# Attention A in a two-layer block on eight cores: queries by tile, one early load of constants, and another order of the stages

## The edit

The unit matrix, a 128x128 causal mask and the two strip columns come in one early load. Tile 1's window mask is made on chip from the causal mask, by VectorE. The q projection is done for tile 0 and tile 1 apart. Tile 0's second scores stand between the two groups of tile 1's maxima. PSUM banks, waits and the order of stage splits follow; tile 1's normalisation comes after tile 0's LayerNorm instead of before its last stage, and block B's first transpose stands ahead of tile 1's last one of attention A. Block B is otherwise as it was, with its causal mask read from the new layout.

```diff
-CONSTS, NCONST = layout(("ident", P), ("mask_b", 3 * P), ("cos", T), ("sin", T), ("before", E * E))
-MASKS_A, NMASKS_A = layout(("mask_a", 3 * P), ("strip", 2))
+CONSTS, NCONST = layout(("ident", P), ("causal", P), ("strip", 2), ("mask_b1", 2 * P), ("cos", T), ("sin", T),
+                        ("before", E * E))
+NEARLY = CONSTS["strip"][1]
 
...
         q_bank_a = [t_bank, o_bank]
-        m_bank_a = [s_bank[0], s_bank[1], y_bank[0], y_bank[1], t_bank, o_bank, qk_bank, s_bank[0], s_bank[1], y_bank[0], t_bank,
-                    o_bank]
-        e_bank_a = [y_bank[1], qk_bank, s_bank[0], s_bank[1], y_bank[0], t_bank, y_bank[1], qk_bank, s_bank[0], s_bank[1], o_bank,
-                    y_bank[0]]
-        max_bank_a = [y_bank[1], o_bank]
-        token_bank_a, head_bank_a, y_bank_a = [t_bank, s_bank[0]], [y_bank[1], s_bank[1]], [qk_bank, y_bank[0]]
+
+
+        m_bank_a = [s_bank[0], s_bank[1], y_bank[0], y_bank[1], qk_bank, s_bank[0], s_bank[1], y_bank[0], qk_bank, s_bank[0],
+                    s_bank[1], y_bank[0]]
+        e_bank_a = [v_bank, t_bank, o_bank, y_bank[1], t_bank, y_bank[1], s_bank[0], s_bank[1], y_bank[0], o_bank, t_bank,
+                    y_bank[1]]
+        max_bank_a = [y_bank[1], y_bank[0]]
+        token_bank_a, head_bank_a, y_bank_a = [o_bank, s_bank[0]], [o_bank, s_bank[1]], [qk_bank, y_bank[0]]
...
-        ident, mask_b = const("ident"), const("mask_b")
+        ident, causal = const("ident"), const("causal")
+        mask_b = [causal, const("mask_b1")]
...
@@ -447,8 +445,7 @@
             @block.scalar
             def _(act):
                 act.dma_start(arena[:, w_a0:w_a0 + W_A["wkv"][1]], w_a_in[:, 0:W_A["wkv"][1]]).then_inc(k_in, 16)
-                act.dma_start(masks_a, masks_a_in).then_inc(masks_in, 16)
-                act.dma_start(ident, consts_in_[:, 0:P]).then_inc(ident_in, 16)
+                act.dma_start(consts[:, 0:NEARLY], consts_in_[:, 0:NEARLY]).then_inc(early_in, 16)
...
                 act.activation(warm[:, 1:2], warm[:, 0:1], ACT.Exp)
-                act.wait_ge(masks_in, 16)
+                act.wait_ge(early_in, 16)
+                act.activation(ident4.rearrange("p (i n) -> p i n", n=P), ident.unsqueeze(1).broadcast_to([P, GH, P]), ACT.Copy)\
+                   .then_inc(ident_done_a, 1)
                 act.wait_ge(k_proj_a, 1)
                 act.activation(k_a, y_bank[1][:, 0:T], ACT.Identity, bias=strip_col(1), scale=strip_col(0))\
                    .then_inc(k_done_a, 1)
                 for c in ACT_EARLY[0]:
                     split_high(c)
-                act.wait_ge(ident_in, 16)
-                act.activation(ident4.rearrange("p (i n) -> p i n", n=P), ident.unsqueeze(1).broadcast_to([P, GH, P]), ACT.Copy)\
-                   .then_inc(ident_done_a, 1)
-                act.wait_ge(q_proj_a, 2)
-                act.activation(q_half(1), q_psum(1), ACT.Copy, scale=strip_col(0)).then_inc(q_act_a, 1)
+                for i in range(GH // 2):
+                    act.wait_ge(q_proj_a, 2 + i + 1)
+                    act.activation(q_half(1, i), q_psum(1, i), ACT.Copy, scale=strip_col(0)).then_inc(q_act_a, 1)
                 for c in ACT_EARLY[1]:
                     split_high(c)
...
@@ -571,14 +568,16 @@
                         split_high(c)
                     if m == OH0_AT:
                         copy_ot_heads(0)
+                        for c in ACT_HEADS:
+                            split_high(c)
                     if m == OT0_AT:
                         copy_ot(0)
                 copy_ot_heads(1)
+                act.wait_ge(cols_in, 16)
+                split_ht_high(0)
                 for c in ACT_LATE[0]:
                     split_high(c)
                 copy_ot(1)
-                act.wait_ge(cols_in, 16)
-                split_ht_high(0)
                 copy_x1(0)
                 for c in ACT_LATE[1]:
                     split_high(c)
@@ -586,11 +585,11 @@
                 for c in ACT_LATE[2]:
                     split_high(c)
                 copy_v(0, 1)
+                for c in ACT_LATE[3]:
+                    split_high(c)
                 split_ht_high(1)
                 copy_v(0, 2)
                 copy_x1(1)
-                for c in ACT_LATE[3]:
-                    split_high(c)
                 copy_v(0, 3)
...
@@ -852,13 +851,19 @@
 
                 dve.memset(warm[:, :], 0.0).then_inc(warmed, 1)
                 dve.memset(unread_w, 0.0).then_inc(warmed, 1)
-                dve.wait_ge(masks_in, 16)
-                for tile in range(TT):
-                    n = P * (tile + 1)
-                    dve.tensor_copy(wide_masks[tile].rearrange("p (i n) -> p i n", n=n),
-                                    mask_a[:, keys(tile)].unsqueeze(1).broadcast_to([P, WCH // n, n])).then_inc(mask_done_a, 1)
-                dve.wait_ge(q_proj_a, 1)
-                dve.tensor_scalar(q_half(0), q_psum(0), strip_col(0), None, ALU.mult).then_inc(q_dve_a, 1)
+                dve.wait_ge(early_in, 16)
+                dve.tensor_copy(wide_masks[0].rearrange("p (i n) -> p i n", n=P), causal.unsqueeze(1).broadcast_to([P, GH, P]))\
+                   .then_inc(mask_done_a, 1)
+
+                w = wide_masks[1].rearrange("p (i k n) -> p i k n", i=2, k=TT)
+                dve.tensor_copy(w[:, :, 1, :], causal.unsqueeze(1).broadcast_to([P, 2, P])).then_inc(mask_done_a, 1)
+                dve.tensor_scalar(w[:, :, 0, SINK:P], causal[:, SINK:P].unsqueeze(1).broadcast_to([P, 2, P - SINK]), -1.0, MASKED,
+                                  ALU.mult, ALU.add).then_inc(mask_done_a, 1)
+                dve.tensor_scalar(w[:, :, 0, 0:SINK], causal[:, 0:SINK].unsqueeze(1).broadcast_to([P, 2, SINK]), 0.0, None,
+                                  ALU.mult).then_inc(mask_done_a, 1)
+                for i in range(GH // 2):
+                    dve.wait_ge(q_proj_a, i + 1)
+                    dve.tensor_scalar(q_half(0, i), q_psum(0, i), strip_col(0), None, ALU.mult).then_inc(q_dve_a, 1)
                 dve.wait_ge(zeroed_a, 1)
...
@@ -867,9 +872,8 @@
                 add_max_rows(1)
                 normalise_a(0)
                 for n in range(LN_COUNT):
-                    if n == LN_COUNT - 1:
-                        normalise_a(1)
                     layernorms_a(0, n)
+                normalise_a(1)
                 split_ht(0)
...
                         if n == 0:
-                            pe.wait_ge(mask_done_a, TT)
+                            pe.wait_ge(mask_done_a, 1)
                             pe.wait_ge(ident_done_a, 1)
                         if n == 3:
                             pe.wait_ge(k_done_a, 1)
                         if n == 4:
-                            pe.wait_ge(q_dve_a, 1)
-                        if n == 5:
-                            pe.wait_ge(q_act_a, 1)
+                            pe.wait_ge(mask_done_a, 4)
                         last_read = [i for i in range(n) if m_bank_a[i] is m_bank_a[n]]
                         if last_read:
                             pe.wait_ge(masked_a, last_read[-1] + 1)
...
                     w = P * (tile + 1)
-                    if steps[0] == 0:
-                        pe.wait_ge(q_dve_a, 1)
+                    if tile:
+                        pe.wait_ge(q_act_a, steps[0] // 4)
                     for i in range(len(heads)):
-                        if steps[0] == 0 and i == GH // 2:
-                            pe.wait_ge(q_act_a, 1)
+                        if tile == 0 and i % 2 == 0:
+                            pe.wait_ge(q_dve_a, i // 2 + 1)
                         for n in steps:
                             _, g, ts = MAX_STEPS[n]
...
                         if m == 0:
+                            pe.wait_ge(v_done_a, 2)
+                        if m in (1, 2):
+                            pe.wait_ge(q_act_a, m)
+                        if m == 3:
                             pe.wait_ge(shifted_a, 1)
-                        if m == 10:
+                        if m == 8:
                             pe.wait_ge(shifted_a, TT)
+                        if m == 9:
+                            pe.wait_ge(ot_done_a, 1)
                         exps = [i for i in range(m) if e_bank_a[i] is e_bank_a[m]]
+                        maxima = [n for n in range(NM) if m_bank_a[n] is e_bank_a[m]]
                         if exps:
                             pe.wait_ge(exp_a, exps[-1] + 1)
-                        else:
-                            maxima = [n for n in range(NM) if m_bank_a[n] is e_bank_a[m]]
+                        elif maxima:
                             pe.wait_ge(masked_a, maxima[-1] + 1)
                         pe.matmul(e_bank_a[m][:, :], wide_masks[tile][:, kt * P:kt * P + P], ident4, start=True, stop=False,
                                   skip_group_check=True)
...
                     pe.wait_ge(oh_done_a, tile + 1)
-                    pe.wait_ge(exp_a, (5, 8)[tile] + 1)
```

(104 more changed lines are left out.)

## What the kernel has to compute

```python
# x: (8, 256, 256) f32
# attention A: 16 query heads of 16, 4 key/value heads, window 128 with 4 sink keys
mask = (j <= i) & ((j >= i - 127) | (j < 4))
att  = softmax(where(mask, (q @ k.T) / 4, -inf))
x    = layernorm(x + (att @ v) @ Wo.T)
# block B: 16 heads of 128 with rotary embedding, causal, then a mixture of experts
a = attention_b(layernorm(x, ln1))
h = x + a
x = layernorm(x + h + moe(layernorm(h, ln2)))   # 4 experts, top 2
```

## Where the time went without the edit

| what | before |
|---|---|
| median of 3 runs | 146.82 us (146.62 to 147.06) |
| profiled execution | 147.09 us, span 145.3 us |
| spans of the eight cores | 144.0 to 145.3 us |
| TensorE (PE) busy | 133.9 us, 92% of the span |
| VectorE (DVE) busy | 95.8 us, 66% |
| ScalarE (ACT) busy | 84.9 us, 58% |
| GpSimd (POOL) busy | 76.7 us, 53% |
| chain that ended last | PE 78%, DVE 6%, DMA 6%, ACT 3%, issue 3% |
| granted TensorE clock, 0 to 44.2 us | 1.00 |
| granted TensorE clock, 48.6 to 60 us | 0.81 |

### One profiled run, no edit

How to read it: one execution, slowest core, us unless ns; L and a number is a source line. 1 busy time by engine, 2 the same in 40 slices (tenths; PEclk the granted TensorE clock), 3 DMA queues, 4 the chain that set the end, 5 groups by cost and what they waited for, 6 DMA issues and landing times.

```text
span 145.3 us, 2968 instructions; the slowest of 8 cores (144.0 to 145.3 us)
## 1 busy us (share of the span) xinstructions
PE 133.9 (92%) x925; PEld 105.4 (73%) x925; DVE 95.8 (66%) x379; ACT 84.9 (58%) x251; POOL 76.7 (53%) x96
## 2 busy tenths in 40 slices
PE   5798999999999999998999998999999998999930
PEld 3285754443689999988899987778889887979710
DVE  1041993116764676989889898776986377688773
ACT  4049167874697212657556569866675477886400
POOL 3019999345798975898977976234533133010000
PEclk9999999999999888899999999999999999999996
DMA  4989899922466710000000000993000000000101
GB/s 103 221 259 302 179 230 332 338 92 72 145 144 184 197 60 0 5 0 0 2 5 0 2 0 11 281 320 153 0 7 0 0 0 5 2 0 0 36 7 36
DMA packets 6776, 13.55 MB, mean 93 GB/s; under 512 B 868, under 2 KB 1768, under 8 KB 6504
## 3 DMA queue, kind: packets, MB, share of 16 engines
q1 hardware_dynamic: 6328, 12.96, 30.4%
q10 hardware_dynamic: 432, 0.39, 1.1%
HBM read 13.09 MB, written 0.26 MB: 92 GB/s over the span
## 4 chain that ended last, share of the span: by engine, by line
PE 78%; DVE 6%; DMA 6%; ACT 3%; issue 3%; SPq 1%; POOL 0%; DVEq 0%; ACTq 0%
PE s_bank L1111 9%; DMA stage<-w_b_dram 6%; PE t_bank L1122 5%; PE qk_bank L118 4%; PE o_bank L1141 3%; PE y_bank L118 3%; PE y_bank L120 3%; PE y_bank L119 3%; PE qk_bank L119 3%; PE qk_bank L120 3%; PE v_bank L118 3%; PE v_bank L120 3%; PE v_bank L119 3%; PE v_bank L1019 3%; PE y_bank L1141 3%
## 5 line engine op out<-in xcount | busy, mean ns | idle before, releaser
L399 POOL TENSOR_TENSOR w_lo<-stage,w_hi 128x512 fp32r<-128x512 f32 x24 | 30.1, 1281 | 17.3 <-ACT w_hi L455 17.2
L526 ACT ACTIVATE pt_b<-t_bank 128x128 f32<-128x128 f32 (+1 forms) x32 | 10.5, 328 | 18.5 <-PE t_bank L1122 18.4
L413 POOL TENSOR_TENSOR arena<-arena,rows_b 128x256 f32<-128x256 f32 x16 | 9.9, 618 | 20.1 <-DVE rows_b L735 20.1
L503 ACT ACTIVATE arena<-arena,rows_b 128x128 f32<-128x128 f32 (+1 forms) x32 | 14.5, 454 | 6.2 <-DVE rows_b L729 6.0
L712 DVE SCALAR_TENSOR_TENSOR qk_ring<-qk_bank,cols,consts 128x256 f32<-128x256 f32 x32 | 13.3, 476 | 5.1 <-PE qk_bank L120 5.1
L424 POOL TENSOR_TENSOR rot<-qk_ring 128x384 f32<-128x384 f32 x16 | 16.2, 1010 | 0.0
L723 DVE CUSTOM_DVE_ANT_0 arena<-s_bank,consts 128x128 f32<-128x128 f32 (+1 forms) x32 | 11.3, 354 | 6.4 <-PE s_bank L1111 3.2
L406 POOL TENSOR_TENSOR w_lo<-stage,w_hi 128x256 fp32r<-128x256 f32 x16 | 11.7, 733 | 6.8 <-ACT w_hi L462 6.8
L455 ACT ACTIVATE w_hi<-stage 128x512 fp32r<-128x512 f32 x24 | 13.9, 627 | 1.7 <-DMA stage<-w_b_dram 1.6
L712 DVE SCALAR_TENSOR_TENSOR qk_ring<-v_bank,cols,consts 128x256 f32<-128x256 f32 x32 | 13.2, 476 | 0.0
L1122 PE MATMUL t_bank<-consts,arena 128*128 128x128 f32 x48 | 11.6, 295 | 1.1 <-ACT arena L510 0.5
(11 more groups left out here) (263 smaller groups left out, 391.1 us busy)
## 6 DMA issues: line engine op xcount, KB each, us to landing
stage<-w_b_dram SPq DMA_DIRECT2D x32, 256.0 KB, 4.5
arena<-w_moe_dram SPq DMA_DIRECT2D x2, 1024.0 KB, 10.9
qk_ring<-rows_dram SPq DMA_DIRECT2D x1, 640.0 KB, 5.9
consts<-consts_dram SPq DMA_DIRECT2D x1, 456.0 KB, 7.3
arena<-xt_dram SPq DMA_DIRECT2D x1, 256.0 KB, 4.1
arena<-w_a_dram SPq DMA_DIRECT2D x1, 256.0 KB, 6.2
xs<-x_dram SPq DMA_DIRECT2D x1, 256.0 KB, 6.3
arena<-w_out_a_dram SPq DMA_DIRECT2D x1, 256.0 KB, 6.5
```

The source lines that it names most:

```text
L399: pool.tensor_tensor(w_lo[:, region(c)], stage[c % NSTAGE][:, :], w_hi[:, region(c)].bitcast(F32), ALU.subtract).then_inc(w_lo_done, 1)
L503: act.activation(probs_b[:, i, 0:n], probs_b[:, i, 0:n], ACT.Exp, bias=neg_max_b[:, i:i + 1], scale=SCALE_B, accum_out=row_sum_b[:, i:i + ...
```

## A guess before measuring

The prediction took TensorE's own order of work to set the time where the change acts. Block B's first V projection starting 0.3 us earlier gave 146.8 - 0.3 = 146.5 us, with a range of 145.4 to 147.5.

## On the chip

The edit cost 0.76% of the run time.

The changed kernel took 148.25 us (median of 14 runs, 147.12 to 149.3), the kernel before 147.08 us (14 runs, 146.62 to 148.06). The ratio is 1.0076, with a 95% interval of 1.0053 to 1.0100: slower by 0.8%, where 146.5 us was forecast.

The account below looks back on a forecast made before the run.

Parts of the forecast that it names:

- the early load lets the masks and the first maxima start earlier: Start of attention A: masks near 9.5 us instead of 11.8, maxima near 11.8 instead of 14.13; perhaps 0.3 us more.
- this lead is spent before tile 1's shift: Attention A: q projection, V and second scores ahead of tile 1's last maxima put its shift near 25.0 us, after 23.40.
- tile 0's branch gets ahead: Attention A, tile 0's output projection: expected near 30.8 us, against 31.8 before.
- Taking tile 1's normalisation out of this LayerNorm: Tile 0's LayerNorm: no longer holding that normalisation ahead of its last stage frees about 1.3 us for tile 0's transposes.
- the copy of tile 1's heads would be held up behind two stage splits: ScalarE's queue before tile 1's projection: the copy comes at 36.4 to 37.0 us, against 36.24 before.
- The first V projection of block B: Start of block B: V starts 0.2 us later to 0.8 us earlier than before, centre 0.3 us earlier.
- from there TensorE is nearly always busy and passes the gain on: From block B's first V projection onward: the 0.3 us gain reaches the end, 146.8 - 0.3 = 146.5 us.
- The strongest way to slower: Hand-over to block B: late heads copy, TensorE idle 1.5 us before tile 1's projection, late second LayerNorm, giving 147.5 us.

Follow-up runs that it names:

- the second: The changed kernel as it is, measured again beside the kernel before on one chip: 147.34 us in its only execution without a core held down, against 145.65 to 146.18.

## Looking back

### Why the prediction was wrong

All starts given here are medians of the eight cores in one profiled execution of each kernel.

- That the early load lets the masks and the first maxima start earlier was right, in size too: 2.3 us was forecast and 0.3 more allowed for smaller early loads, and both came 2.6 us earlier (masks at 8.63 us instead of 11.23, maxima at 11.01 instead of 13.59). The early loads shrank from 257 to 129 KB, and the q projection began 0.26 us earlier (6.77 instead of 7.03).
- That this lead is spent before tile 1's shift was right: 1.6 us later was forecast, and it came 1.0 us later (23.85 instead of 22.87). That tile 0's branch gets ahead was right too: its output projection was forecast 1.0 us earlier, and the LayerNorm behind it started 1.15 us earlier (30.12 instead of 31.27). Taking tile 1's normalisation out of this LayerNorm was to free 1.3 us, and from its start to its last stage it took 2.54 us instead of 3.83.
- That the copy of tile 1's heads would be held up behind two stage splits was right: 0.2 to 0.8 us later was forecast, and it came 0.5 us later (36.19 instead of 35.72). ScalarE began the splits 0.14 us after the transposes and spent 1.14 us on them, and TensorE waited 1.17 us. With the copy moved ahead of the two splits in the changed kernel, the wait was 0.47 us, and the median span of a core was 142.45 us, against 143.55 of the kernel before on the same chip; the ratio was 0.9924 (0.9874 to 0.9975). So this wait withheld most of what the new order of attention A can give.
- The first V projection of block B was forecast 0.3 us earlier and started as before (37.59 instead of 37.57), within the 0.2 us later to 0.8 earlier that had been allowed.
- The step that failed is "from there TensorE is nearly always busy and passes the gain on". It assumed that TensorE goes on after the wait at the speed at which it had stopped. The main cause of the slowdown is the clock: after the 1.17 us of idling, and another 0.59 us shortly before it, 3 of 8 cores ran at a granted clock of 0.50, and a V matmul took 0.43 us instead of 0.23. Each such core lost 1.6 us, against a forecast gain of 0.3. With one unread matmul in the wait and nothing else changed, none of 14 cores fell (six in one execution, eight in another), and the ratio was 0.9988 (0.9968 to 1.0008). With only ScalarE's new order put into the kernel before, TensorE waited 2.20 us and 4 of 8 cores fell.
- For the cores that kept the clock the forecast of 0.3 us less was not far off: they ended level with the kernel before in the first measurement (median span of a core 144.7 us for both) and 0.3 us ahead in the second (143.3 against 143.6). But the time is the slowest core's, and in both profiled executions of the changed kernel three of eight cores lost 1.6 us and the slowest was one of them.
- The strongest way to slower was named with the right wait (1.5 us of idling ahead of tile 1's projection), but a lower clock after it had no part in its 147.5 us. The kernel before could have warned: it does unread matmuls between tile 1's two groups of transposes, and its granted clock was 1.00 on all eight cores there, with TensorE busy 1.93 to 1.98 of the 2 us from 34 to 36. The change moves these matmuls ahead of both groups, which leaves a wait of 0.59 us between them, and puts nothing into the new wait of 1.17 us behind them. Their move alone was not run.

The Trainium skill, page "TensorE: Matmul & The Clock Gate", section "What's actually happening", describes the clock as gated by how busy the engine has been, by an observation that runs freely and does not start with the kernel. By that rule the same wait would fall differently into the observation on each core, and some would fall and others not; the traces agree as far as that goes, with 3 of 8 cores at 0.50 in one execution and 3 of 8, others, in a second.

What stays open: why a given core falls. The cores that fell and those that kept the clock waited equally long, 1.17 us.

### What to carry to other kernels

When a branch is brought forward, look at what its last hand-over waits for: a copy that stands behind deferrable work in its engine's queue can withhold the whole gain; moving it ahead of that work made the kernel 1.1 us faster than the one before here. Price a new wait of TensorE with the slower clock that may follow as well as with its own length, and on several cores by the slowest of them. If the wait can't be removed, an unread matmul in it is a cheap guard: 0.86 us of useless work in a 1.17 us gap brought the ratio to 0.9988, where the kernel without it had 1.0076 in the first measurement and, on the chip of the unread matmul, 147.34 us in one execution against 145.65 to 146.18 of the kernel before.

### What the runs showed of the hardware

- After a wait of 1.17 us, with 0.59 us of idling shortly ahead of it, the granted clock fell to 0.50 on 3 of 8 cores, twice; after one of 2.20 us on 4 of 8. With 0.59 and 0.47 us, or 0.59 and 0.31 us, it fell on 0 of 6 and 0 of 14.
- The granted clock was still 1.00 in the idle stretch itself and fell after TensorE had taken up work again: on core 1 of the first execution work began again at 36.41 us, and the clock was 1.00 from 36.0 to 36.5, 0.58 from 36.5 to 37.0 and 0.50 from 37.0 to 38.5. The price was nearly the same each time: 8.44 to 8.47 us instead of 6.84 to 6.86 over the same stretch on all six cores of the changed kernel that fell.
- With 128 KB less in the early loads, the 256 KB of q weights landed 5.4 us after their issue instead of 5.8 (medians of eight cores; 4.8 to 5.8 against 5.2 to 6.2). No run changed the loads alone, so that they are the cause is not shown.
